# Folding the causal square of the scores into 192 columns for two heads

**Trace summary.** One profiled execution on the slowest core, in us unless ns is written; L12 is line 12 of the kernel. 1 busy time (PEld: TensorE's weight loads), 2 busy tenths in 40 slices (PEclk: granted clock), 3 DMA queues, 4 the chain that ended last, 5 costly groups with the idle time before them and its releaser, 6 DMA issues.

```text
span 269.2 us, 6301 instructions
## 1 busy us (share of the span) xinstructions
PE 229.3 (85%) x2256; PEld 172.3 (64%) x2264; DVE 200.8 (75%) x439; ACT 174.9 (65%) x463; POOL 112.7 (42%) x113
## 2 busy tenths in 40 slices
PE   7877992998999999999999999889749579789963
PEld 7765762776677777777777877667427356456752
DVE  4432473678678979979979776787798999999970
ACT  1344672567967867876876876798835646478962
POOL 2700011003524624633642641441716474569893
PEclk9997997799999999999999999999998979799999
DMA  6681694044334234224225115213031000001111
GB/s 202 170 253 41 198 262 91 2 83 86 69 75 95 71 73 94 72 64 87 49 53 105 43 44 98 61 26 55 2 49 29 19 23 19 33 29 39 42 58 58
DMA packets 37662, 20.35 MB, mean 76 GB/s; under 512 B 12788, under 2 KB 37376, under 8 KB 37632
## 3 DMA queue, kind: packets, MB, share of 16 engines
q1 hardware_dynamic: 34560, 17.14, 27.5%
q10 hardware_dynamic: 3072, 2.82, 3.5%
HBM read 7.35 MB, written 2.10 MB: 35 GB/s over the span
## 4 chain that ended last, share of the span: by engine, by line
PE 48%; DVE 27%; issue 8%; SPq 6%; DMA 5%; POOL 2%; ACT 2%; ACTq 1%; DVEq 0%; POOLq 0%
PE bank L953 13%; PE bank L1015 8%; PE s_banks L1003 7%; DVE hrn L905 7%; DVE h_amax L888 6%; PE s_banks L997 5%; DVE probT L733 5%; PE bank L1057 5%; PE bank L1038 4%; DMA QS<-full 3%; DMA w_rows<-in_L_xattn_Wq 2%; SPq L249 2%; PE bank L929 2%; SPq L242 2%; POOL hq L628 1%
## 5 line engine op out<-in xcount | busy, mean ns | idle before, releaser
L392 ACT ACTIVATE prob<-s_banks,negm 128x128 f32<-128x128 f32 x256 | 72.9, 368 | 38.3 <-DVE negm L725 36.7
L725 DVE TENSOR_REDUCE negm<-s_banks 128x4 f32<-128x512 f32 x64 | 43.8, 686 | 29.4 <-PE s_banks L1003 29.1
L733 DVE COPY probT<-bank 128x512 f32<-128x512 f32 x64 | 43.9, 687 | 10.4 <-PE bank L1015 10.4
L1015 PE MATMUL bank<-ident_f,prob 128*128 128x128 f32 x256 | 41.5, 286 | 7.9 <-DVE probT L733 7.9
L628 POOL TENSOR_TENSOR hq<-hrn,h_mag 128x1024 bf16<-128x1024 f32 x16 | 30.6, 1912 | 24.5 <-DVE hrn L905 24.2
L1015 PEld LDWEIGHTS bank<-ident_f,prob 128*128 128x128 f32 x256 | 28.0, 143 | 16.2 <-issue 12.6
L953 PE MATMUL bank<-cT,wT 128*128 128x256 f32 x128 | 33.2, 406 | 0.0
L525 POOL TENSOR_TENSOR rs<-ve,neg_half 128x2 f32<-128x2 f32 x8 | 6.3, 790 | 56.3 <-DVE ve L678 56.0
L997 PE MATMUL s_banks<-mask_q,ident_b 128*128 128x256 bf16 x128 | 19.9, 280 | 10.0 <-POOL QC L553 5.1
L478 ACT ACTIVATE s_banks<-s_banks 128x512 f32<-128x512 f32 x32 | 18.0, 581 | 15.2 <-PE s_banks L1164 14.6
L953 PEld LDWEIGHTS bank<-cT,wT 128*128 128x128 f32 x128 | 25.1, 206 | 3.2
(11 more groups left out here) (114 smaller groups left out, 409.3 us busy)
## 6 DMA issues: line engine op xcount, KB each, us to landing
oden<-oT SPq DMA_DIRECT2D x64, 64.0 KB, 2.4
KS<-full SPq DMA_DIRECT2D x32, 64.0 KB, 2.3
VS<-full SPq DMA_DIRECT2D x64, 32.0 KB, 2.0
out<-full SPq DMA_DIRECT2D x16, 128.0 KB, 1.7
QS<-full SPq DMA_DIRECT2D x29, 64.0 KB, 2.3
X<-in_x ACTq DMA_DIRECT2D x1, 1536.0 KB, 7.7
cbuf<-in_ctx SPq DMA_DIRECT2D x6, 256.0 KB, 3.0
fc_rows<-in_L_ffn_w_fc SPq DMA_DIRECT2D x1, 1024.0 KB, 5.9
```

Source lines behind the costliest of these rows:

```text
L392: ins = nc.scalar.activation(prob[:, k % 4, u, s, :], s_banks[:, 2 * (k % 2) + u, s * P:(s + 1) * P], ACT.Exp, bias=negm[:, k % 4, u, s:s ...
L725: V.tensor_reduce(negm[:, k % 4, :, :], s_banks[:, 2 * (k % 2):2 * (k % 2) + 2, 0:2 * P].rearrange("p u (s t) -> p u s t", s=2), axis=AX.X ...
L733: V.tensor_copy(probT[:, k % 4, :, :, :].rearrange("p u s t -> p (u s t)"), pt_bank(k)[:, :])\
L1015: ins = T.transpose(pt_bank(k)[:, (2 * u + s) * P:(2 * u + s + 1) * P], prob[:, k % 4, u, s, :], ident_f[:, :])
```

**Timings so far.**

- time, median of 3 runs: 271.31 us (271.07 to 271.72)
- span of the profiled execution: 269.2 us
- PE busy: 229.3 us (85%)
- VectorE (DVE) busy: 200.8 us (75%)
- ScalarE (ACT) busy: 174.9 us (65%)
- GpSimd (POOL) busy: 112.7 us (42%)
- chain that ended last: PE 48%, DVE 27%, issue 8%

**Task.**

```python
qh = (q @ Wq.T + bq).reshape(B, N_HEADS, Sq, HEAD_DIM)
kh = (k @ Wk.T + bk).reshape(B, N_HEADS, Skv, HEAD_DIM)
vh = (v @ Wv.T + bv).reshape(B, N_HEADS, Skv, HEAD_DIM)
scores = einsum('bhqd,bhkd->bhqk', qh, kh) / sqrt(HEAD_DIM)
scores = where(triu(ones((Sq, Sq), bool), k=1), -inf, scores)
attn = softmax(scores, axis=-1)
out = einsum('bhqk,bhkd->bhqd', attn, vh).reshape(B, S, E)
x = x + out @ Wp.T + bp
x = x + lowprec_linear(gelu(lowprec_linear(layernorm(x), w_fc, b_fc)), w_proj, b_proj)
```

**Patch.** Queries are split into an early half (0 to 63) and a late half (64 to 127) of each head. A late query row sees all 128 keys, an early one only the first 64. Two heads share a bank: columns 0 to 127 hold the late queries of both heads (one in each half of the partitions), columns 128 to 191 hold the early ones. The mask matmul covers 128 columns in place of 256. Each 128x128 score matmul becomes a 64x128 and a 64x64 one. Maxima and exponentials are split the same way. Late parts are transposed as they were; early parts of two banks are transposed together, and VectorE copies them out in two copies, one within the lower half of the partitions, one from the upper half to the lower. The half of probT that no early part fills is set to zero once. Keys, queries and values are laid out for this, with one more copy of GpSimd per step for the values.

```diff
 def copy_proj(p, t):          # ScalarE
-        if t < 2:
-            ins = nc.scalar.activation(full..."p (g n c r) -> p c g n r"...)
+        if t == 1:
+            ins = nc.scalar.activation(full..."p (n c r) -> p c n r"..., bias=bias_q, scale=SCALE)
+        elif t == 0:
+            for h in range(2):
+                ins = nc.scalar.activation(full..."p (g h n c r) -> p c h g n r"...)
 def exps(k):                  # ScalarE
     for u in range(2):
-        for s in range(2):
-            ins = nc.scalar.activation(prob[:, k % 4, u, s, :],
-                                       s_banks[:, 2 * (k % 2) + u, s * P:(s + 1) * P],
-                                       ACT.Exp, bias=negm[:, k % 4, u, s:s + 1])
+        g = 2 * (k % 2) + u
+        nc.scalar.activation(p_late[:, k // 2 % 2, g, :], s_banks[:, g, 0:P],
+                             ACT.Exp, bias=negm[:, k % 4, 0, u:u + 1])
+        ins = nc.scalar.activation(p_early[:, k // 2 % 2, g, :], s_banks[:, g, P:P + HP],
+                                   ACT.Exp, bias=negm[:, k % 4, 1, u:u + 1])
 # GpSimd, before the steps
+    for n in range(2):
+        nc.gpsimd.memset(probT[:, n, :, 0, :], 0.0).then_inc(sm["zero_set"], 1)
+def values_apart(p, par):     # GpSimd, once before the steps and at the end of each step but the last
+    pool.wait_ge(sm["v_stacked"], 16 * 2 * NG * (p + 1))
+    if p > 1:
+        pool.wait_ge(sm["v_done"], p - 1)
+    nc.gpsimd.tensor_copy(VC[par][:, :, :].rearrange("p m (h j r) -> p m h j r", h=2, j=NJ),
+                          VS[par][:, :].rearrange("p (j h r m) -> p m h j r", j=NJ, h=2, m=NM))\
+        .then_inc(sm["v_apart"], 1)
 def maxes(k):                 # VectorE
-    V.tensor_reduce(negm[:, k % 4, :, :],
-                    s_banks[:, 2 * (k % 2):2 * (k % 2) + 2, 0:2 * P].rearrange("p u (s t) -> p u s t", s=2),
-                    axis=AX.X, op=ALU.max, negate=True).then_inc(sm["max_done"], 1)
+    g = 2 * (k % 2)
+    V.tensor_reduce(negm[:, k % 4, 0, :], s_banks[:, g:g + 2, 0:P],
+                    axis=AX.X, op=ALU.max, negate=True)
+    V.tensor_reduce(negm[:, k % 4, 1, :], s_banks[:, g:g + 2, P:P + HP],
+                    axis=AX.X, op=ALU.max, negate=True).then_inc(sm["max_done"], 1)
 def copy_pt(k):               # VectorE
-    V.tensor_copy(probT[:, k % 4, :, :, :].rearrange("p u s t -> p (u s t)"), pt_bank(k)[:, :])\
+    g = 2 * (k % 2)
+    V.tensor_copy(probT[:, k // 2 % 2, g:g + 2, 1, :],
+                  t_bank[:, 0:2 * P].rearrange("p (u s) -> p u s", u=2))\
         .then_inc(sm["pt_copied"], 1)
+def copy_early_even(q):       # VectorE, behind every second copy_pt
+    V.tensor_copy(probT[0:HP, q % 2, 0:NG:2, 0, :],
+                  t_bank[0:HP, 2 * P:4 * P].rearrange("p (u s) -> p u s", u=2))\
+        .then_inc(sm["pe_copied"], 1)
+    V.tensor_copy(probT[0:HP, q % 2, 1:NG:2, 0, :],
+                  t_bank[HP:P, 2 * P:4 * P].rearrange("p (u s) -> p u s", u=2))\
+        .then_inc(sm["pe_moved"], 1)
 def scores(i, w, par):        # TensorE
     for g in range(NG):
-        T.matmul(s_banks[:, g, 0:2 * P], ident_b[:, :], mask_q..., start=True, stop=False)
-    for s in range(2):
-        n = 2 * w + s
-        for g in range(NG):
-            rows = slice(32 * g, 32 * g + HD)
-            ins = T.matmul(s_banks[:, g, s * P:(s + 1) * P], QC[par][rows, n, :],
-                           KS[par][rows, :]..., start=False, stop=(s == 1))
+        T.matmul(s_banks[:, g, HP:HP + P], ident_b[:, :], mask_q..., start=True, stop=True)
+    keys = KS[par][:, :].rearrange("p (j h n w) -> p n h j w", j=NJ // KC, h=2, n=NN)
+    for late in range(2):
+        for s in range(2):
+            n = 2 * w + s
+            lo = HP * (1 - s if late else s)
+            for g in range(NG):
+                rows = slice(32 * g, 32 * g + HD)
+                if late:
+                    ins = T.matmul(s_banks[lo:lo + HP, g, 0:P], QC[par][rows, 1, n, :],
+                                   keys[rows, n, :], start=False, stop=True, skip_group_check=True)
+                else:
+                    ins = T.matmul(s_banks[lo:lo + HP, g, P:P + HP], QC[par][rows, 0, n, :],
+                                   keys[rows, n, 0], start=False, stop=True, skip_group_check=True)
 def transpose_probs(k):       # TensorE
+    q, half = divmod(k, 2)
...
+    if q and half == 0:
+        pe.wait_ge(sm["pe_copied"], q)
+        pe.wait_ge(sm["pe_moved"], q)
     for u in range(2):
-        for s in range(2):
-            ins = T.transpose(pt_bank(k)[:, (2 * u + s) * P:(2 * u + s + 1) * P],
-                              prob[:, k % 4, u, s, :], ident_f[:, :])
+        ins = T.transpose(t_bank[:, u * P:(u + 1) * P], p_late[:, q % 2, 2 * half + u, :], ident_f[:, :])
+    if half:
+        for u in range(2):
+            ins = T.transpose(early_t(u), p_early[:, q % 2, 2 * u:2 * u + 2, :]..., ident_f[:, :])
 def attend(i, w):             # TensorE
+    pe.wait_ge(sm["pe_copied"], NW * i + w + 1)
+    pe.wait_ge(sm["pe_moved"], NW * i + w + 1)
...
+            halves = probT[:, w % 2, g, :, :]...[:, s:4 - s:3 - 2 * s, :]
             ins = T.matmul(out_b[32 * g:32 * g + 32, m * P:(m + 1) * P], V1[i % 2][:, m, g, b, :],
-                           probT[:, (2 * w + g // 2) % 4, g % 2, s, :], start=True, stop=True)
+                           halves, start=True, stop=True)
```

More of the change, by code:

```diff
@@ L23 @@
 NW = 4
+NN = 2 * NM
+HP = P // 2
+RH = RPH // 2
 def build_program(nc, x, ctx, Wq, bq, Wk, bk, Wv, bv, Wp, bp, w_fc, b_fc, w_proj, b_proj, out):
@@ L45, in build_program @@
         ones_b = sb("ones_b", [65, P], bf16)
-        mask_q = sb("mask_q", [P, 2, P], bf16)
+        mask_q = sb("mask_q", [P, 2, HP], bf16)
         col_i = sb("col_i", [P, P], i32)
         col_f = sb("col_f", [P, P])
-        colt_i = sb("colt_i", [P, P], i32)
-        colt_f = sb("colt_f", [P, P])
+        colt_i = sb("colt_i", [P, HP], i32)
+        colt_f = sb("colt_f", [P, HP])
         row_i = sb("row_i", [P, 1], i32)
@@ L92, in build_program @@
         KS = [sb(f"KS{n}", [P, NJ // KC * P]) for n in range(2)]
-        QC = [sb(f"QC{n}", [P, 2 * NM, P]) for n in range(2)]
+        QC = [sb(f"QC{n}", [P, 2, NN, HP]) for n in range(2)]
         VS = [sb(f"VS{n}", [P, NJ // KC * P // 2]) for n in range(2)]
+        VC = [sb(f"VC{n}", [P, NM, P]) for n in range(2)]
         w_rows = sb("w_rows", [P, 3, KC, E])
@@ L99, in build_program @@
         negm = sb("negm", [P, 4, 2, 2])
-        prob = sb("prob", [P, 4, 2, 2, P])
-        probT = sb("probT", [P, 4, 2, 2, P])
+        p_late = sb("p_late", [P, 2, NG, P])
+        p_early = sb("p_early", [P, 2, NG, HP])
+        probT = sb("probT", [P, 2, NG, 2, P])
         oT = sb("oT", [P, NJ, 2, 4, RPH])
@@ L140, in build_program @@
             bn1 ag1 eps1 pow1 xn_ready tx_done tx_copied tc_done tc_copied
-            proj_done proj_copied q_stacked k_stacked v_stacked q_apart bias_scaled
-            s_done max_done exp_done pt_done pt_copied av_done v_done v_copied
+            proj_done proj_copied q_stacked k_stacked v_stacked q_apart v_apart bias_scaled
+            s_done max_done exp_done zero_set pt_done pt_copied pe_copied pe_moved av_done v_done v_copied
             o_copied o_moved lden_done rden_done newton onrm_done y_done y_copied
@@ L199, in q_bank, with early_t @@
             return work0[:, t * P:(t + 1) * P] if t < 2 else t_bank[:, 0:P]
-        def pt_bank(k):
-            return t_bank
+        def early_t(u):
+            return t_bank[:, 2 * P + u * P:2 * P + (u + 1) * P]
         block = es.enter_context(nc.Block())
@@ L326, in copy_proj @@
                     src = proj_bank(p, t)[:, c * PT:(c + 1) * PT]
-                    if t < 2:
+                    if t == 1:
                         ins = nc.scalar.activation(
-                            full[t][:, :].rearrange("p (g n c r) -> p c g n r", g=NG, n=2 * NM, c=KC)[:, c],
-                            src.rearrange("p (g n r) -> p g n r", g=NG, n=2 * NM), ACT.Identity,
-                            bias=(bias_q[:, c:c + 1] if t else bias[:, t, c:c + 1]), scale=(SCALE if t else 1.0))
+                            full[t][:, :].rearrange("p (n c r) -> p c n r", c=KC, r=RH)[:, c],
+                            src.rearrange("p (n r) -> p n r", r=RH), ACT.Identity,
+                            bias=bias_q[:, c:c + 1], scale=SCALE)
+                    elif t == 0:
+                        for h in range(2):
+                            ins = nc.scalar.activation(
+                                full[t][:, :].rearrange("p (g h n c r) -> p c h g n r", g=NG, h=2, n=NN,
+                                                        c=KC)[:, c, h],
+                                src.rearrange("p (g n h r) -> p h g n r", g=NG, n=NN, h=2)[:, h],
+                                ACT.Identity, bias=bias[:, t, c:c + 1])
                     else:
@@ L344, in copy_tx @@
                     act.wait_ge(sm["proj_done"], 3 * p - 1)
```

(79 more changed lines are left out.)

4 lines of the change are left out of this document (1 added, 3 removed).

**Outcome.** Slower: a run takes 3.3% more time than it did.

The changed kernel takes 280.59 us (median of 4 runs, 279.95 to 281.11) beside 271.51 us for the kernel before on the same chip: a ratio of 1.0333, 95% interval 1.0284 to 1.0382. It is slower.

The account below looks back on a forecast made before the run. The prediction took TensorE to bound the kernel where the change acts. TensorE +1, VectorE +3, the earlier copy -2.5 and GpSimd's start +1 made about 2.5 us more: 273.5 us, range 266.5 to 280.

Parts of the forecast that it names:

- its other side: Faster, chance 0.33: small score tiles overlap at about 30 ns each, VectorE's extra work fits its gaps, time about 265 us.
- the zeroing of the transposed probabilities (probT) and the first values copy: On GpSimd at the start of the kernel: these may add up to 1 us.
- The copy that TensorE waits for comes earlier and gives back 2 to 3 us: VectorE's probability copy, 7.1 us of TensorE waits, comes about 0.2 us earlier behind a shorter copy, giving back 2 to 3 us.
- VectorE's 11.5 us more work costs 3 us: Split maxima and copies add 0.36 us per wave on VectorE, 11.5 us overall; waves with weight rounding stretch 3 us in all.
- The doubled score matmuls cost 0.47 us more per wave: On TensorE, score matmuls go from 16 to 32 per wave; at 36 ns each about 1.15 us, 0.47 more.
- Paid by the instruction: Narrow TensorE tiles seem to cost per instruction, not per column: about 42 ns for scores, 36 ns for the attention product.
- The mask's saving of 0.22 us: On TensorE, the mask matmul halves per wave, from 0.44 us to about 0.22.
- the ground of the sum: TensorE bounds the kernel where the change acts, and its work stays about level: 0.03 us more per wave, 1 us over 32.

**Why the prediction was wrong.**

The main cause of the slowdown is where the new GpSimd copy of the values stands in GpSimd's fixed order: behind the queries' copy and ahead of the next normalisation, with a wait for the values' transfers. GpSimd idled 42.5 us in front of 9.1 us of copying. With the same copy moved behind the normalisation and its power, and nothing else changed, the kernel took 274.67 us instead of 280.59 us (ratios to the kernel before 1.0121 and 1.0333): that gives back 5.9 of the 9.1 us lost. With that copy alone added to the kernel before, the time rose by 4.0 us, to 275.14 us (ratio 1.0141, 1.0098 to 1.0185).

- **Side and size.** The forecast was slower, 273.5 us, with 280 us as the upper bound; measured were 280.59 us. The side was right by luck, as its reasons did not hold. (Its terms, 2.5 us on top of 271.3 us, add up to 273.8 us, and the 265 us of its other side lie outside its own range, whose lower bound was 266.5 us.)
- **GpSimd: the step that failed.** The prediction counted only the zeroing of the transposed probabilities (probT) and the first values copy there, up to 1 us at the start, where the first scores came 0.26 us later (21.92 against 21.66 us). The copy of every later step was in the diff and had no term in the sum, neither for its work nor for its wait. Its wait was the cost: the normalisation behind it started at 95.88 us instead of 90.09 us, the power for the second layer norm came late, and VectorE's list stood behind that layer norm. The Trainium skill, "Perfetto Trace Analysis", section "Tensor Engine Instruction (MATMUL, LD_WEIGHTS)", says that VectorE, ScalarE and GpSimd work as strict first-in-first-out queues; the trace agrees, as the normalisation started right behind the copy, at 95.88 us, although its last input was ready at 90.59 us.
- **The copy that TensorE waits for comes earlier and gives back 2 to 3 us: wrong in sign.** The copy did get shorter, 0.69 to 0.42 us, but TensorE's wait for it rose from 7.1 to 16.8 us, since VectorE was itself waiting; with the values copy moved it was 10.3 us, still more than before.
- **VectorE's 11.5 us more work costs 3 us: the size of the work was near, its price was not shown.** Halves took 0.42 and 0.28 us as estimated, and its busy time rose by 8.4 us, where 11.5 us were forecast. With both early copies left out, 27.6 us less busy time than with them, the changed kernel took 280.94 us, the same as with them (280.59 us). With GpSimd's order mended too, leaving them out changed the ratio from 1.0121 (1.0092 to 1.0149) to 1.0149 (1.0032 to 1.0266), which shows no gain and leaves room for one of up to 0.9%.
- **The doubled score matmuls cost 0.47 us more per wave: wrong in sign.** From the first score matmul to the transposes behind it the 16 instructions of before took 0.66 us (63.88 to 64.54 us), the 32 narrow ones 0.52 us (61.46 to 61.98 us). "Paid by the instruction" was carried over from tiles that fill all 128 columns or all rows. The Trainium skill, "TensorE: Matmul & The Clock Gate", section "Part 3: Packing small matmuls — row/col tiling", lets tiles on different row and column groups run at the same time; the 0.52 us agree. The mask's saving of 0.22 us was right (0.53 to 0.31 us from mask to scores).
- **So the ground of the sum was wrong as well.** TensorE's work was not level: it fell by 10.8 us. Nor did TensorE bound the changed kernel: it holds 24% of the chain that ended last, against 48% before. The way given for the other side had the smaller work right, and its 265 us did not come, because the shorter waves ran into waits: the third step starts at 67.92 us, as before (67.88 us), after 3.60 us of idling for the queries, and its first wave took 7.50 us at a granted clock of 0.64, against 5.60 us at 1.00.

What stays open is the rest, about 1.2% (3.6 us) with the copy moved. The trace shows it mainly in the third and the fourth step, where TensorE waits for the queries and then has a lowered clock: the fifth step starts 4.7 us late, the eighth 3.8 us. With the queries' transfers put ahead of the output transfers in SyncE's order and the values copy left out, that wait is gone and the ratio is still 1.0106 (1.0022 to 1.0189). But the lowered clock stayed: the first wave of the third step took 9.18 us, at a clock of 0.66 from 65 to 72 us, behind waits of 1.03 and 1.26 us for ScalarE. In that trace the attention steps end level with those of the kernel before (the first feed-forward matmul starts at 192.12 against 192.23 us), and the 3.1 us more come in the feed-forward part, which the change leaves as it was, at a clock of 0.66 from 200 to 210 us against 0.83. So the rest is not the wait for the queries alone; how much of it is the clock was not separated, and filling matmuls in the wait did not keep the clock up.

**What to carry to other kernels.**

Price a small operation by its wait and by what stands behind it in its engine's order, not by its work: one that waits for a late transfer holds up all that follows, however idle the engine is. Put it where its input has already landed, and behind work that others wait for. Before counting a gain on the bounding engine, look how far the transfers and the other engines' lists for the next step are behind: here, even with the values copy moved, TensorE was busy 13.2 us less than before (216.1 against 229.3 us), and the steps from the fifth on still took 20.0 to 20.9 us, where the kernel before took 20.8 to 21.1 us.

**What the runs showed of the hardware that was not expected.**

- 32 score matmul instructions on 16x64 tiles of different row and column groups took 0.52 us, about 16 ns each, where 16 on 16x128 tiles took 0.66 us, about 41 ns each, from the first start to the transposes behind them (changed kernel, then the kernel before):

```profile
61.46 0.37 PE L1059 MATMUL s_banks<-KS,QC 16*64 16x64 f32 x16
61.63 0.42 PE L1056 MATMUL s_banks<-KS,QC 16*64 16x128 f32 x16
61.98 0.44 PE L1072 MATMUL bank<-ident_f,p_late 128*128 128x128 f32 x2
```

```profile
63.88 0.73 PE L1003 MATMUL s_banks<-KS,QC 16*128 16x128 f32 x16
64.54 0.66 PE L1015 MATMUL bank<-ident_f,prob 128*128 128x128 f32 x4
```

- Filling a wait is no sure way to keep TensorE's clock. After 0.95 us of idling, 60 small bf16 matmuls took 5.24 us (87 ns each on average). The clock was 1.00 in the first of these us (65.5 to 66.5 us), 0.75 in the next, and 0.50 (1.2 GHz) from 67.5 to 76 us, all the while with TensorE busy.
- Shorter work can end up slower through the clock. After 3.60 us of idling the folded wave of the third step took 7.50 us at a clock of 0.64 between its levels, although its work is less than that of the same wave before the fold, which took 5.60 us at 1.00. The Trainium skill, "TensorE: Matmul & The Clock Gate", section "Part 1: The HAM clock gate (the "warmup" mystery)", ties the clock to how busy TensorE has been recently; this row agrees, while in the fill above the clock fell although TensorE was busy.
